# A gated delta-rule attention block between two feed-forward layers: the instruction order of all engine queues is changed

### What is the reference?

```python
def step(St, inp):                       # for each of 512 tokens, 8 sequences, 16 heads
    q_, k_, v_, a_, b_ = inp
    sk = jnp.einsum('bhij,bhj->bhi', St, k_)
    err = sk - v_
    Sn = a_[..., None, None] * St - b_[..., None, None] * err[..., None] * k_[..., None, :]
    o_ = jnp.einsum('bhij,bhj->bhi', Sn, q_)
    return (Sn, o_)
...
x = x + 0.5 * _L0_ffn_ref(_layernorm(x, axis=-1), ...)
x = x + _L0_attn_ref(_layernorm(x, axis=-1), ...)   # q, k, v: projection, causal 4-tap convolution, silu;
                                                    # the scan above; layernorm, sigmoid gate, projection Wo
x = x + 0.5 * _L0_ffn_ref(_layernorm(x, axis=-1), ...)
```

### What does the change do?

The calls on all five queues stand in another order; what each call computes, its tiles and its semaphores stay as they were. In the loop GpSimd's `strengths` moves from near the end of a pass to the beginning of the next one, `key_low` moves to the place right behind `root`, `query_low` ahead of `gated`, and `state` to the end of the pass, behind `gated`. VectorE's pass has one exchange: `mixing` behind `level(s - 1, 0)` and a tap. ScalarE and TensorE have about a dozen pieces each in other places. The diff shows the loop's passes; the written-out first and last passes, which are left out here, are reordered in the same way.

```diff
--- before.py
+++ after.py
@@ -1170,9 +1170,9 @@
             sp.dma_start(pair_tiles(kit, x), w_pairs[x]).then_inc(m["dma_pairs"], 16)
 
         def step(s):
+            load_decay(s + 3)
+            load_cum(s + 1)
             turn_k(s + 2)
-            load_cum(s + 1)
-            load_decay(s + 3)
             load_pairs(s)
             load_last(s)
 
...
@@ -1432,19 +1432,19 @@
                                     ALU.subtract).then_inc(m["pool_ol"], 1)
 
         def step(s):
+            strengths(s)
             system16(s - 1)
             first_inverse(s - 1)
             w_low(s - 3)
             scaled_k(s - 2)
             low(s - 4)
             root(s - 3)
+            key_low(s)
+            scaled_q(s - 2)
             system_low(s - 1)
-            scaled_q(s - 2)
-            key_low(s)
+            query_low(s)
+            gated(s - 3)
             state(s - 2)
-            gated(s - 3)
-            strengths(s + 1)
-            query_low(s)
 
         def root2(e):
 
...
@@ -1951,9 +1951,9 @@
             tap(s + 2, 1, 2)
             level(s - 2, 4)
             tap(s + 2, 1, 3)
-            mixing(s - 1)
             level(s - 1, 0)
             tap(s + 2, 2, 1)
+            mixing(s - 1)
             level(s - 2, 5)
             tap(s + 2, 2, 2)
             output(s - 4)
...
@@ -2884,11 +2884,10 @@
             nc.scalar.activation(oh[:, :, :], oa[:, :, :], ACT.Copy).then_inc(m["act_oh"], 1)
 
         def step(s):
+            first_solution(s - 2)
             affine(s - 3)
-            first_solution(s - 2)
-            silu(s + 2, 1)
             level(s - 1, 1)
-            query_high(s)
+            silu(s + 2, 2)
             gate(s + 2)
             acc(s + 3, 0)
             level(s - 1, 2)
...
@@ -2899,16 +2898,17 @@
             one(s + 2)
             level(s - 1, 3)
             silu(s + 3, 0)
-            silu(s + 2, 2)
+            first_inverse(s)
             key_high(s + 1)
-            first_inverse(s)
             acc(s + 3, 2)
+            right_side(s - 1)
             level(s - 1, 4)
             normed(s - 2)
+            silu(s + 3, 1)
             level(s, 0)
-            right_side(s - 1)
             level(s - 1, 5)
             row_ends(s)
+            query_high(s + 1)
 
         def z_normed(e):
 
...
@@ -3864,17 +3864,18 @@
                 mm.then_inc(m[f"pe_pj{j}"], 1)
 
         def step(s):
-            level_b(s - 1, 0)
+            level_a(s - 2, 5)
             project(s + 2, 3, 0)
             project(s + 2, 3, 1)
+            level_b(s - 1, 0)
             level_b(s - 2, 5)
+            project(s + 2, 3, 2)
             out_turned(s - 3)
             level_a(s - 1, 1)
-            project(s + 2, 3, 2)
             first_solution(s - 2)
             project(s + 3, 0, 0)
+            project(s + 3, 0, 1)
             level_b(s - 1, 1)
-            project(s + 3, 0, 1)
             check_solution(s - 2)
             project(s + 3, 0, 2)
             level_a(s - 1, 2)
...
@@ -3883,24 +3884,23 @@
             level_b(s - 1, 2)
             project(s + 3, 1, 0)
             project(s + 3, 1, 1)
+            project(s + 3, 1, 2)
             level_a(s - 1, 3)
-            project(s + 3, 1, 2)
             read(s - 2, 0, U // 2)
             read(s - 2, U // 2, U)
             level_b(s - 1, 3)
             gram_q(s)
+            first_inverse(s)
             project(s + 3, 2, 0)
             project(s + 3, 2, 1)
             update(s - 2)
-            first_inverse(s)
+            project(s + 3, 2, 2)
             level_a(s - 1, 4)
-            project(s + 3, 2, 2)
             v_turned(s - 1)
             state_k(s - 1)
+            level_a(s, 0)
             level_b(s - 1, 4)
-            level_a(s, 0)
             output(s - 3)
-            level_a(s - 1, 5)
 
         def z_turned(e):
 
...
```

More of the change, by code:

```diff
@@ L1521, in _ @@
         system16(0)
+        query_low(0)
         first_inverse(0)
-        scaled_k(1)
-        query_low(0)
         system_low(0)
         key_low(1)
-        strengths(1)
+        strengths(2)
+        query_low(1)
         system16(1)
         first_inverse(1)
-        query_low(1)
+        key_low(2)
         system_low(1)
-        strengths(2)
-        key_low(2)
         query_low(2)
+        query_low(3)
+        strengths(3)
         system16(2)
         first_inverse(2)
-        system_low(2)
[L1538 to L1544, removed]
+        scaled_k(1)
+        w_low(0)
+        root(0)
+        scaled_q(1)
+        state(1)
+        key_low(3)
+        system_low(2)
         gated(0)
+        scaled_k(2)
         system16(3)
@@ L1559, in _ @@
         system16(4)
-        strengths(5)
+        first_inverse(4)
         scaled_k(3)
-        first_inverse(4)
         w_low(2)
-        scaled_q(3)
         root(2)
         low(1)
+        strengths(5)
+        key_low(5)
+        system_low(4)
+        gated(2)
+        scaled_q(3)
         query_low(5)
-        system_low(4)
-        key_low(5)
-        gated(2)
         system16(5)
+        first_inverse(5)
         low(2)
-        first_inverse(5)
+        strengths(6)
+        root(3)
         scaled_k(5)
         system_low(5)
-        root(3)
         key_low(6)
+        gated(3)
         query_low(6)
-        strengths(6)
-        gated(3)
-        low(3)
         system16(6)
         first_inverse(6)
+        system_low(6)
         w_low(4)
+        root(4)
+        low(3)
         key_low(7)
+        strengths(7)
         query_low(7)
-        root(4)
+        gated(4)
         scaled_q(5)
-        strengths(7)
-        system_low(6)
-        strengths(8)
         state(5)
-        gated(4)
         system16(7)
         first_inverse(7)
+        strengths(8)
         w_low(5)
         scaled_k(6)
+        scaled_q(6)
+        root(5)
         low(4)
-        root(5)
+        state(6)
         key_low(8)
         system_low(7)
-        state(6)
-        scaled_q(6)
         gated(5)
-        strengths(9)
         query_low(8)
@@ L1672, in _ @@
-        system_low(STEPS - 10)
-        key_low(STEPS - 9)
+        low(STEPS - 13)
+        scaled_k(STEPS - 11)
+        w_low(STEPS - 12)
+        system_low(STEPS - 10)
+        root(STEPS - 12)
+        key_low(STEPS - 9)
+        state(STEPS - 11)
+        query_low(STEPS - 9)
+        strengths(STEPS - 9)
+        gated(STEPS - 12)
         scaled_q(STEPS - 11)
-        query_low(STEPS - 9)
-        gated(STEPS - 12)
+        strengths(STEPS - 8)
+        system16(STEPS - 9)
+        first_inverse(STEPS - 9)
@@ L1692, in _ @@
+        first_inverse(STEPS - 8)
+        w_low(STEPS - 10)
         low(STEPS - 11)
-        first_inverse(STEPS - 8)
         scaled_k(STEPS - 9)
-        w_low(STEPS - 10)
+        root(STEPS - 10)
         strengths(STEPS - 7)
-        system_low(STEPS - 8)
-        root(STEPS - 10)
+        key_low(STEPS - 7)
         query_low(STEPS - 7)
-        key_low(STEPS - 7)
+        gated(STEPS - 10)
         scaled_q(STEPS - 9)
-        gated(STEPS - 10)
         system16(STEPS - 7)
         first_inverse(STEPS - 7)
-        strengths(STEPS - 6)
+        system_low(STEPS - 7)
@@ L1716, in _ @@
         w_low(STEPS - 8)
+        scaled_q(STEPS - 7)
+        root(STEPS - 8)
         low(STEPS - 9)
+        state(STEPS - 7)
         system_low(STEPS - 6)
+        key_low(STEPS - 5)
+        gated(STEPS - 8)
         query_low(STEPS - 5)
[L1720 to L1723, removed]
         strengths(STEPS - 4)
-        gated(STEPS - 8)
+        scaled_k(STEPS - 6)
+        low(STEPS - 8)
         system16(STEPS - 5)
         first_inverse(STEPS - 5)
-        scaled_k(STEPS - 6)
         w_low(STEPS - 7)
+        system_low(STEPS - 5)
         root(STEPS - 7)
+        scaled_q(STEPS - 6)
         key_low(STEPS - 4)
-        low(STEPS - 8)
         state(STEPS - 6)
-        scaled_q(STEPS - 6)
+        query_low(STEPS - 4)
         gated(STEPS - 7)
-        system_low(STEPS - 5)
         strengths(STEPS - 3)
-        query_low(STEPS - 4)
-        scaled_k(STEPS - 5)
         system16(STEPS - 4)
         first_inverse(STEPS - 4)
+        system_low(STEPS - 4)
+        root(STEPS - 6)
         w_low(STEPS - 6)
         low(STEPS - 7)
-        root(STEPS - 6)
+        scaled_k(STEPS - 5)
+        scaled_q(STEPS - 5)
         key_low(STEPS - 3)
+        gated(STEPS - 6)
+        query_low(STEPS - 3)
         root2(1)
[L1747 to L1750, removed]
+        strengths(STEPS - 2)
         system16(STEPS - 3)
@@ L1771, in _ @@
         gated(STEPS - 4)
-        query_low(STEPS - 1)
         system16(STEPS - 1)
         first_inverse(STEPS - 1)
+        w_low(STEPS - 3)
         scaled_k(STEPS - 2)
+        root(STEPS - 3)
         low(STEPS - 4)
-        w_low(STEPS - 3)
-        root(STEPS - 3)
+        state(STEPS - 2)
         scaled_q(STEPS - 2)
-        state(STEPS - 2)
         root2(2)
@@ L1784, in _ @@
         hidden_low(2)
+        hidden_low(3)
         gated(STEPS - 3)
+        scaled_k(STEPS - 1)
```

(237 more changed lines are left out.)

1885 lines of the change are left out of this document (896 added, 989 removed).

### Where does the old version spend its time?

How to read it: one execution, slowest core, us unless ns; L and a number is a source line. 1 busy time by engine, 2 the same in 40 slices (tenths; PEclk the granted TensorE clock), 3 DMA queues, 4 the chain that set the end, 5 groups by cost and what they waited for, 6 DMA issues and landing times.

```text
span 2327.4 us, 66772 instructions
## 1 busy us (share of the span) xinstructions
PE 2209.8 (95%) x25520; PEld 1665.2 (72%) x25520; DVE 2011.9 (86%) x4283; ACT 2042.2 (88%) x4148; POOL 2078.2 (89%) x2159
## 2 busy tenths in 40 slices
PE   4999999999999999999999999999999999999999
PEld 2555677777777777777777777777777777777765
DVE  8888998888988888888888889888898888998644
ACT  3876899999999999999999999999999999899865
POOL 4875799999999999999999999999999999999975
PEclk8999999999999999999999999999999999999999
DMA  5342122222322222212321222212322232222001
GB/s 140 124 148 72 39 52 42 39 48 47 63 62 52 47 47 47 45 36 47 83 46 49 47 48 47 40 41 65 65 57 39 46 68 47 47 38 47 22 28 46
DMA packets 174236, 128.93 MB, mean 55 GB/s; under 512 B 122848, under 2 KB 135136, under 8 KB 173792
## 3 DMA queue, kind: packets, MB, share of 16 engines
q1 hardware_dynamic: 173920, 124.66, 24.0%
HBM read 85.69 MB, written 13.77 MB: 43 GB/s over the span
## 4 chain that ended last, share of the span: by engine, by line
POOL 41%; PE 31%; issue 13%; ACT 9%; DVE 5%; DMA 0%; SPq 0%; POOLq 0%; ACTq 0%; DVEq 0%
PE bank L3862 7%; POOL k_wide L1318 4%; POOL k_narrow L1385 4%; POOL k_wide L1377 4%; POOL k_narrow L1424 4%; PE bank L3931 3%; POOL a_q L1414 3%; POOL k_narrow L1368 3%; POOL a_k L1405 3%; POOL k_narrow L1354 3%; POOL k_solve L1431 3%; POOL a_rstd L1395 3%; POOL k_diag L1303 2%; PE bank L3829 2%; PE bank L831 2%
## 5 line engine op out<-in xcount | busy, mean ns | idle before, releaser
L1932 DVE SCALAR_TENSOR_TENSOR k_rows<-bank,k_prm,k_rows 128x511 f32<-128x511 f32 (+2 forms) x1152 | 850.1, 740 | 10.2 <-ACT k_rows L2732 4.4
L3862 PE MATMUL bank<-k_z,k_kqv 128*128 128x512 f16 x2304 | 634.0, 380 | 5.6 <-DVE k_rows L1932 4.1
L2841 ACT ACTIVATE k_wide<-bank 128x512 f16<-128x512 f32 x640 | 383.6, 600 | 83.0 <-PE bank L3697 82.4
L1864 DVE TENSOR_TENSOR k_y<-bank,k_masks 128x256 f16<-128x256 f32 x768 | 317.6, 414 | 15.0 <-PE bank L3683 14.0
L2732 ACT ACTIVATE k_rows<-bank,k_prm 128x512 f32<-128x512 f32 x384 | 299.0, 779 | 19.4 <-PE bank L3862 19.0
L3697 PE MATMUL bank<-k_wide,k_y 128*128 128x64 f16 x3072 | 271.1, 193 | 0.1
L1424 POOL TENSOR_TENSOR k_narrow<-k_narrow,k_rows 128x512 f32<-128x512 f32 x128 | 204.3, 1596 | 54.2 <-ACT k_narrow L2875 54.0
L3697 PEld LDWEIGHTS bank<-k_wide,k_y 128*128 128x128 f16 x3072 | 206.7, 98 | 43.4 <-DVE k_y L1864 1.5
L3695 PE MATMUL bank<-k_y,k_wide 128*128 128x64 f16 x2560 | 236.1, 193 | 0.9 <-DVE k_y L1864 0.7
L3683 PEld LDWEIGHTS bank<-k_wide 128*128 128x128 f16 x3072 | 169.6, 97 | 90.2 <-ACT k_wide L2841 74.0
L3862 PEld LDWEIGHTS bank<-k_z,k_kqv 128*128 128x128 f16 x2304 | 175.9, 98 | 81.1 <-issue 6.6
(11 more groups left out here) (176 smaller groups left out, 6863.8 us busy)
## 6 DMA issues: line engine op xcount, KB each, us to landing
a_decay<-decay_rows SPq DMA_DIRECT2D x128, 258.0 KB, 4.1
k_solve<-cumulative_rows SPq DMA_DIRECT2D x96, 258.0 KB, 3.7
weight_pairs<-k_wide SPq DMA_DIRECT2D x15, 512.0 KB, 3.0
k_kqv<-weight_pairs SPq DMA_DIRECT2D x9, 512.0 KB, 4.5
stream<-in_L_attn_x SPq DMA_DIRECT2D x8, 512.0 KB, 7.7
out<-stream SPq DMA_DIRECT2D x7, 512.0 KB, 2.9
k_rows<-in_L_attn_Wk SPq DMA_DIRECT2D x4, 512.0 KB, 4.6
k_rows<-in_L_attn_Wq SPq DMA_DIRECT2D x4, 512.0 KB, 5.2
```

Of the source, the lines that this page charges most:

```text
L1864: nc.vector.tensor_tensor(even(y16[:, j], mb), bank[LEV[par]][:, 0:U * C // 2].rearrange("p (u b m) -> p u b m", u=U, m=mb), masks[:, j].r ...
L1932: nc.vector.scalar_tensor_tensor(out=dst[:, d:S], in0=bank[PJ[j % 2]][:, 0:S - d], scalar=prm[:, i, U * (n // B) + u, TAPS - 1 - d:TAPS - ...
L2841: nc.scalar.activation(both, bank[LEV[par]][:, :].rearrange("p (two b m) -> p two b m", two=2, m=mb), ACT.Copy).then_inc(m[f"act_lev{par}" ...
L3862: mm = pe.matmul(bank[PJ[j % 2]][:, :], wt, z16[:, zh, k, cols], start=(x == 0), stop=(x == 5))
```

### How fast was the old version?

| what | value |
|---|---|
| median of three runs | 2329.66 us (2328.46 to 2329.69) |
| the profiled execution | 2329.14 us, span 2327.4 us |
| TensorE busy | 2209.8 us, 95% of the span |
| GpSimd busy | 2078.2 us, 89% |
| ScalarE busy | 2042.2 us, 88% |
| VectorE busy | 2011.9 us, 86% |
| chain that ended last | GpSimd 41%, TensorE 31%, issue 13%, ScalarE 9%, VectorE 5% |

### Did it help?

Slower: a run takes 1.2% more time than it did.

The changed kernel takes 2357.32 us (2356.52 to 2358.47) against 2329.32 us for the one before: slower by 28 us, ratio 1.0121 with a 95% interval of 1.0104 to 1.0139. The spans of the two profiled executions differ by 29.4 us (2356.8 and 2327.4).

A forecast was written before the change was run, and what follows sets the result against it. The prediction took GpSimd and TensorE to set the pace together. Of 47 us from the stretch plus 20 us of filled wait, 67 us, it counted 25 us: 2329.7 - 25 = 2305 us, range 2270 to 2342.

The forecast's parts named there:

- the stretch: Extra time of GpSimd's `state` (0.96 us) and `gated` (0.75 us) when overlapping VectorE's scan, about 55 times each: 94 us.
- GpSimd and TensorE set the pace together: In the loop, GpSimd is busy 284.3 and TensorE 288.4 of 300 us; of overlapping scan and wide GpSimd operation, the second waits.
- Half of the stretch vanishes: On GpSimd's queue, moving `state` and `gated` away from the scan was taken to save 47 of 94 us.
- `query_low` ahead of `gated` fills 20 of the 54 us: On GpSimd's queue, `query_low` was to fill part of the 54.0 us wait for ScalarE's tile: 20 us.
- Most of a gain is not won: TensorE's idle time, 11.6 us per 300, some 73 us over the loop, limits the gain; level chains need part of it.
- the 25 us counted out of 67: Gain counted for the whole kernel, out of 67 us saved or filled on GpSimd's queue.
- The other side: Scan beside the low parts, nothing saved; later `gated` delays `low` and TensorE's output 0.15 us a step: 2349 us; slower 0.24.

### Why was the prediction wrong?

It forecast 2305 us, 25 us less, and the time rose to 2357 us, 28 us more and above the range. The main cause has two parts. First, nothing was saved: the place where GpSimd collides with VectorE's scan only moved, from `state` and `gated` to `query_low`, at 3.6 us per four steps of the loop instead of 3.35. Second, TensorE's new order, which the prediction put at nothing, needs more of TensorE's time for the same products. With the scan cut to a quarter, so that the stretch is nearly gone, TensorE is 99.6% busy in both kernels, and four steps still take 60.07 us in the new order against 59.17 in the old, 25 us over the whole kernel. With the whole scan four steps take 62.44 us instead of 61.47, which is 25 of the 29 us between the two profiled spans; TensorE is busy 60.28 us of them instead of 59.12 and idle 2.16 instead of 2.34.

GpSimd's new order has a share as well: with its loop pass alone put back in the old order the kernel took 2344.1 us, 13 of the 28 us less; with ScalarE's `affine` ahead of `first_solution` again as well, 2340.3 us, 17 of 28. With the whole scan the shares of the two queues overlap, and no run shows how the 28 us divide between them.

- **GpSimd and TensorE set the pace together; a wide GpSimd operation and the scan block each other, and the second waits.** Right for the kernel before. With the scan cut to a quarter the kernel before fell by 68 us and the changed one by 71 us, and TensorE filled from 96.2% to 99.6% in the former. The Trainium skill, "SBUF — State Buffer", section "Who interferes with whom", says that a VectorE instruction with two SBUF inputs contends with a GpSimd instruction that reads SBUF, and that the one issued second blocks until the first is through. The trace agrees on which of the two waits: 103 `query_low` that start just after a scan has begun have a median of 2.06 us, against 1.157 us in the kernel before. The wait is somewhat shorter than a full block: 0.90 us where 1.10 us of the scan were left.
- **Half of the stretch vanishes because the scan falls on `root`, 47 us off GpSimd's queue.** This is the step that failed first. In the loop the scan met `query_low`, never `root`. Over four steps the stretch was 0.96 and 0.96 us on `state` and 0.67 and 0.76 us on `gated` before, 3.35 us in all; after, it is 0.85 to 0.99 us on each `query_low`, 3.6 us. The trace before allowed an estimate of the place: there the scan began 5.0 to 5.4 us after the start of `root`. In the new order `query_low` follows `root` (1.7 us) and, in three of four steps, three wide operations of some 1.1 us each, and so comes some 5 us after that start; the scan of the changed kernel began 5.1 to 5.5 us after it.
- **`query_low` ahead of `gated` fills 20 of the 54 us in which GpSimd waits for ScalarE.** Failed. `gated` waits 10.1 us, but `query_low` waits 71.6 us for `query_high`: together 60.7 us before and 81.7 us after, a loss of 21 us. The change also put `query_high`, `first_solution` and a `silu` between ScalarE's `normed` and `affine`, so that `affine` ends 3.05 us behind `normed` instead of 2.01. In that order `query_low` is a stopgap: with `gated` put back ahead of it and nothing else, `gated` waited 187.9 us and the kernel took 2370.7 us, though the scan then stretched almost nothing.
- **Most of a gain is not won, since TensorE has 11.6 us of idle time per 300, some 73 us over the loop.** As a limit this held: with the short scan the kernel before won 68 us, and TensorE then had almost no idle time left; the 25 us counted out of 67 were too few against that. What failed is that TensorE's own work was taken as fixed, without a reason, though its queue was reordered too. Its f32 products of `v_turned`, `state_k` and `read` now stand behind products of 128 x 64 instead of 128 x 512, and take 11.41 us per four steps instead of 10.74.
- **The other side: nothing saved, and a later `gated` delays TensorE's output by 0.15 us a step, 2349 us.** Its first half came true; no row gave the 0.15 us. The later `gated` struck elsewhere: once in four steps ScalarE's `gate` waits for it (34.1 us instead of 6.0) and TensorE's projection for `gate` (25.0 us, 1.3 before). That is the third step of a sequence, 15.77 us instead of 15.21, more than half of the 0.97 us. With GpSimd's old pass that wait of ScalarE falls to 13.2 us.

Left open is the rest of the way back. With GpSimd's old pass and `affine` first the profiled span was still 10.1 us above the kernel before, in the main 7.9 us in the loop and 4.8 us in the 13 steps behind it, less 2.5 us gained ahead of it. TensorE was idle for 0.71 us per four steps in that run, less than in the kernel before, so the loop's part lies in the main on TensorE's queue; why the 13 steps are longer is open. That TensorE's order costs as much with the whole scan as with the short one is argued, not shown: with its old pass alone put back the kernel took 2376.3 us, since TensorE then waited for ScalarE's levels (118.5 us against 36.8 from 600 to 2100 us). With GpSimd's and ScalarE's old passes both it took 2355.2 us, with TensorE waiting for ScalarE as well. No run had a scan beside `root`, so what that would give is open too.

### What carries over to other kernels?

When two engines block each other, moving one operation saves only if the other engine stands still or does something that does not collide at that moment: list what stands within one duration of the new place before counting a gain. A stretch that lies in the shadow of a wait is worth the difference of the two; an order nearly free of collisions (2370.7 us) was slower here than the one with a collision in nearly every step (2357.3 us). Price the reordering of the engine that has little idle time left, too: the same TensorE products took 0.90 us more per four steps in another order, when nothing else held them. And where engines run fixed queues against each other, follow every reordered operation to the engine that consumes it and price the wait there (here `gated` to `gate` to the projection), since the sum on the engine itself does not show it.

### What did the runs show of the hardware?

When VectorE's scan and a wide GpSimd operation overlap, the one that starts second is lengthened by less than what is left of the first. A `query_low` that starts 0.12 us behind the scan has 1.10 us of the scan (1.22 us) ahead of it and is 0.90 us longer (2.06 - 1.157 us). The scan that started 0.06 us behind a `key_low` of 1.17 us, with 1.11 us of it left, was 0.97 us longer (2.19 - 1.22 us). Some 0.15 to 0.2 us of the blocked operation thus seem to overlap with the one that blocks.

On TensorE, a group of 128 x 128 f32 products starts more slowly behind f16 products of 128 x 64 than behind such of 128 x 512, though the engine is not idle between them. The first product of `read` (L3792) is followed by the next after 193 ns instead of 109, the first of `v_turned` (L3712) after 144 ns instead of 109. In every run with TensorE's new order the four lines of such products (`v_turned`, `state_k`, `read`) take 11.4 to 11.5 us per four steps, and in every run with the old order 10.74 us.
